# Relative-position bias in attention: added to the scores by matmul instead of multiplied into the exponentials

### What is the reference?

```python
def _L0_attn_ref(inputs, Wq, Wk, Wv, Wo, rel_emb):
    q = split_heads(inputs @ Wq)
    k = split_heads(inputs @ Wk)
    v = split_heads(inputs @ Wv)
    position_bias = compute_bias(rel_emb, qlen, qlen)
    scores = jnp.einsum('bnqd,bnkd->bnqk', q, k) + position_bias
    attn = jax.nn.softmax(scores, axis=-1)
    hidden = jnp.einsum('bnqk,bnkd->bnqd', attn, v)
    ...
    return hidden @ Wo
...
x = x + _L0_attn_ref(_layernorm(x, axis=-1), Wq, Wk, Wv, Wo, rel_emb)
x = x + _L0_ffn_ref(_layernorm(x, axis=-1), w1, w2)
```

### What was edited?

The DRAM table holds the bias itself instead of its exponential. The loaded, partition-reversed table goes straight into `m_e` or `m_o`. In the loop the bias is added in PSUM: after the two score matmuls, two matmuls with `j_sb` as weights and a 512-wide slice of the table as moving operand accumulate onto the scores. The multiplies on VectorE are gone, and the value matmuls wait for the exp.

```diff
-                                               func=AF.Exp, bias=zeroc[0:N_HEADS],
+                                               func=AF.Identity, bias=zeroc[0:N_HEADS],
...
-                r.wait("scalar", "V", r.val("V"))
                 r.wait("sync", "T", r.val("T"))
                 for side, mbuf in ((0, m_e), (1, m_o)):
                     h = 2 * hp + side
-                    ld = r.dma("sync", "dS", mpp,
+                    ld = r.dma("sync", "dS", mbuf,
                                bass.AP(tensor=g_dram.tensor, offset=h * GN,
                                        ap=[[1, 128], [1, MU]]))
-                    r.wait("tensor", "dS", ld)
-                    w = MU // 8
-                    for c in range(8):
-                        h_, tv = tinc()
-                        E("tensor", lambda T, c=c, w=w, h_=h_: T.matmul(
-                            PS[:, 2048:2048 + w], j_sb[:], mpp[:, w * c:w * (c + 1)],
-                            start=True, stop=True).then_inc(h_, 1))
-                        r.wait("scalar", "T", tv)
-                        E("scalar", lambda S, mbuf=mbuf, c=c, w=w: S.copy(
-                            mbuf[:, w * c:w * (c + 1)], PS[:, 2048:2048 + w]))
-                        sc = r.inc("scalar", "S")
-                        r.wait("tensor", "S", sc)
-                    r.wait("sync", "S", sc)
-
-                m_ready = r.val("S")
-                r.wait("vector", "S", m_ready)
+                r.wait("tensor", "dS", ld)
...
+                            off = min(max(U0 - (128 * kt - 512 * qg), 0), MU - 512)
                             E("tensor", lambda T, kt=kt, q_sl=q_sl, j=j: T.matmul(
                                 ps[2 * j], kTp[0:64, 128 * kt:128 * (kt + 1)],
-                                qTp[0:64, q_sl], start=True, stop=True,
+                                qTp[0:64, q_sl], start=True, stop=False,
                                 tile_position=(0, 0)))
+                            E("tensor", lambda T, kt=kt, q_sl=q_sl, j=j: T.matmul(
+                                ps[2 * j + 1], kTp[64:128, 128 * kt:128 * (kt + 1)],
+                                qTp[64:128, q_sl], start=True, stop=False,
+                                tile_position=(64, 0)))
+                            E("tensor", lambda T, j=j, off=off: T.matmul(
+                                ps[2 * j], j_sb[:], m_e[:, off:off + 512],
+                                start=False, stop=True))
                             h_, tv_s = tinc()
-                            E("tensor", lambda T, kt=kt, q_sl=q_sl, j=j, h_=h_: T.matmul(
-                                ps[2 * j + 1], kTp[64:128, 128 * kt:128 * (kt + 1)],
-                                qTp[64:128, q_sl], start=True, stop=True,
-                                tile_position=(64, 0)).then_inc(h_, 1))
+                            E("tensor", lambda T, j=j, off=off, h_=h_: T.matmul(
+                                ps[2 * j + 1], j_sb[:], m_o[:, off:off + 512],
+                                start=False, stop=True).then_inc(h_, 1))
...
                             sc_hist[(qg, kt)] = r.inc("scalar", "S")
-                            off = min(max(U0 - (128 * kt - 512 * qg), 0), MU - 512)
-                            r.wait("vector", "S", sc_hist[(qg, kt)])
-                            E("vector", lambda V, ewg=ewg, off=off: V.tensor_tensor(
-                                out=ewg[:, 0:512], in0=ewg[:, 0:512],
-                                in1=m_e[:, off:off + 512], op=ALU.mult))
-                            E("vector", lambda V, ewg=ewg, off=off: V.tensor_tensor(
-                                out=ewg[:, 512:1024], in0=ewg[:, 512:1024],
-                                in1=m_o[:, off:off + 512], op=ALU.mult))
-                            vv_hist[(qg, kt)] = r.inc("vector", "V")
...
-                            r.wait("tensor", "V", vv_hist[(qg, pkt)])
+                            r.wait("tensor", "S", sc_hist[(qg, pkt)])
```

### What does the profiler show before the change?

One profiled execution on the slowest core, in us unless ns is written; L12 is line 12 of the kernel. 1 busy time (PEld: TensorE's weight loads), 2 busy tenths in 40 slices (PEclk: granted clock), 3 DMA queues, 4 the chain that ended last, 5 costly groups with the idle time before them and its releaser, 6 DMA issues.

```text
span 9949.4 us, 50369 instructions; the slowest of 8 cores (9888.5 to 9949.4 us)
## 1 busy us (share of the span) xinstructions
PE 3021.0 (30%) x10652; PEld 945.6 (10%) x10652; DVE 3189.3 (32%) x4720; ACT 2177.8 (22%) x2471; POOL 85.1 (1%) x164
## 2 busy tenths in 40 slices
PE   0000003455555410023315414555555200133145
PEld 0000001111111100011102101111111000011012
DVE  0455540223222215536630111222222146266500
ACT  0000010345544300012210002544554001022100
POOL 0000000000000000000000000000000000000000
PEclk9999998677767755566657757777776655566577
DMA  3313112100000131120022222000001320300132
GB/s 67 101 59 108 58 60 51 38 21 13 13 17 21 42 112 34 33 52 23 24 61 73 69 58 46 13 17 21 13 13 31 92 71 25 59 25 21 38 80 73
DMA packets 661870, 459.69 MB, mean 46 GB/s; under 512 B 546242, under 2 KB 579140, under 8 KB 653380
## 3 DMA queue, kind: packets, MB, share of 16 engines
q1 hardware_dynamic: 652868, 447.81, 15.7%
q0 software_dynamic: 8704, 8.66, 0.8%
HBM read 209.23 MB, written 143.79 MB: 35 GB/s over the span
## 4 chain that ended last, share of the span: by engine, by line
DVE 21%; DMA 20%; ACT 18%; PE 16%; SPq 11%; issue 7%; DVEq 5%; ACTq 2%; PEldq 0%; PEld 0%; POOL 0%; POOLq 0%
SPq L103 9%; ACT AR L723 8%; PE PS L981 4%; DMA ARF<-w_in 4%; DVE qst_b L290 3%; DVEq L276 3%; DVE qst_u L298 3%; DVE qst_c L285 3%; PE PS L652 3%; SPq L106 2%; ACT qst_t L944 2%; DVE AR L312 2%; PE PS L741 2%; ACT AR L913 2%; PE PS L678 2%
## 5 line engine op out<-in xcount | busy, mean ns | idle before, releaser
L907 PE MATMUL PS<-AR 128*128 128x512 bf16 x2016 | 508.4, 419 | 2430.1 <-DMA AR<-xq_dram 1557.5
L730 DVE TENSOR_TENSOR AR<-AR 128x512 bf16<-128x512 bf16 x1024 | 435.6, 425 | 2426.4 <-ACTq L92 2426.4
L723 ACT ACTIVATE AR<-PS,neg40c 128x1024 bf16<-128x1024 f32 x1024 | 1140.2, 1113 | 319.0 <-issue 174.5
L981 PE MATMUL PS<-AR 128*128 128x512 bf16 x1984 | 455.5, 389 | 737.6 <-DMA AR<-hq_dram 676.7
L741 PE MATMUL PS<-AR 128*65 128x512 bf16 x1024 | 454.2, 444 | 461.3 <-DVEq L92 458.5
L710 PE MATMUL PS<-AR 64*128 64x512 bf16 x1024 | 452.5, 467 | 138.6 <-ACTq L92 138.6
L600 PE MATMUL PS<-AR 128*128 128x512 bf16 x448 | 138.5, 461 | 1107.9 <-DMA AR<-wv_bf 1045.4
L907 PEld LDWEIGHTS PS<-AR 128*128 128x128 bf16 x2016 | 211.1, 106 | 2727.7 <-issue 2536.5
L715 PE MATMUL PS<-AR 64*128 64x512 bf16 x1024 | 453.9, 469 | 0.0
L748 PE MATMUL PS<-AR 128*65 128x512 bf16 x1024 | 452.6, 442 | 0.0
L733 DVE TENSOR_TENSOR AR<-AR 128x512 bf16<-128x512 bf16 x1024 | 428.9, 419 | 0.0
(11 more groups left out here) (114 smaller groups left out, 3736.1 us busy)
## 6 DMA issues: line engine op xcount, KB each, us to landing
ARF<-w_in SPq DMA_DIRECT2D x64, 512.0 KB
ARF<-w_in SPq DMA_DIRECT2D x32, 1024.0 KB
xtile<-x_in SPq DMA_DIRECT2D x64, 512.0 KB
hq_dram<-AR SPq DMA_DIRECT2D x32, 1024.0 KB
AR<-g_dram SPq DMA_DIRECT2D x32, 992.0 KB
x_dram<-x1t SPq DMA_DIRECT2D x32, 512.0 KB
xtile<-x_dram SPq DMA_DIRECT2D x32, 512.0 KB
xtile<-x_dram SPq DMA_DIRECT2D x64, 256.0 KB
```

Of the source, the lines that this page charges most:

```text
L723: E("scalar", lambda S, ewg=ewg, j=j: S.activation(out=ewg[:, 0:1024], in_=PS[:, 1024 * j:1024 * (j + 1)], func=AF.Exp, bias=neg40c[:], sc ...
L730: E("vector", lambda V, ewg=ewg, off=off: V.tensor_tensor(out=ewg[:, 0:512], in0=ewg[:, 0:512], in1=m_e[:, off:off + 512], op=ALU.mult))
L907: E("tensor", lambda T, tt=tt, dc=dc, hg=hg: T.matmul(ps[hg], xqT[dc][:, 128 * tt:128 * (tt + 1)], w1qT[dc][:, 512 * hg:512 * (hg + 1)], s ...
L981: T.matmul(ps[bk], hqT[hc][:, 128 * ttl:128 * (ttl + 1)], w2qT[hc][:, 512 * dg:512 * (dg + 1)], start=(hc == 0), stop=False))
```

### How long did it take before?

| what | value |
|---|---|
| time, median of 3 | 9934.75 us (9923.43 to 9935.38) |
| profiled execution, its own time | 9951.19 us |
| its span, slowest core (core 4) | 9949.4 us |
| TensorE matmul busy | 3021.0 us (30%), 10652 matmuls |
| VectorE busy | 3189.3 us (32%) |
| ScalarE busy | 2177.8 us (22%) |
| exp, L723 | 1140.2 us, 1024 of 1113 ns |
| multiplies, L730 and L733 | 435.6 and 428.9 us, 1024 each of 425 and 419 ns |
| score matmuls, L710 and L715 | 452.5 and 453.9 us, 1024 each |
| value matmuls, L741 and L748 | 454.2 and 452.6 us, 1024 each |
| reversal matmuls, L678 | 145.9 us, 256 |
| table loads from `g_dram` | 32 of 992.0 KB |
| granted TensorE clock, loop of one head pair (2438 to 2547 us) | 0.81 |

### What did the forecast say?

The prediction took the table build as a serial chain and ScalarE as setting the loop's pace where TensorE's clock is high. Its terms summed as 9935 - 400 (build) + 15 (loop) = 9550 us, range 9460 to 9680.

### What happened to the run time?

The kernel now needs 4.3% less time.

The changed kernel takes 9501.58 us (median of 8 runs, 9491.31 to 9514.26) against 9935.06 us (8 runs): 0.9566 of the time before, 95% interval 0.9555 to 0.9576, a gain of 433 us. The time forecast was 9550 us, in a range of 9460 to 9680.

What follows compares the result with a forecast made beforehand.

Steps and rivals of the forecast that it cites:

- The two small terms of the loop: Score loop, 64 query groups: up to 1.8 us lost at each start, about 1 us gained at each end; net 0 to 50 us lost.
- The way to the other side: Score loop: TensorE stays at the low clock throughout, adding about 1065 us, for some 10,600 us; slower was given 0.05.
- the sum: Whole kernel: 9935 us before, less 400 for the table build, plus 15 for the loop, gives 9550 us.

### Why was the prediction right?

**The main cause is the table build, and it was sized right.** The forecast said that in each of the 16 head-pair passes 34 us of loading and reversing in turns would shrink to about 9 us of two loads, 25 us x 16 = 400 us, all on the path because nothing else runs there. The trace shows 523.5 us of build before and 118.9 after, 405 us. Both of the forecast's terms were a little long, 34 against an average of 32.7 and 9 against 7.4, and that cancels in the difference. With the new build alone, multiplies and all, the kernel took 9524 us against 9947; with the old build put back and the bias matmuls kept it took 9944. So the build carries the gain, and the loop's rewriting by itself shows none.

**The loop keeps ScalarE's pace.** The forecast put TensorE's turn, its own time for a tile, with two more matmuls of 512 columns at 1.31 us at the high clock, under the 1.36 us from one exp to the next. It is 1.29, and the exps still start 1.36 us apart. That the margin is thin was shown by a third bias matmul: the step became 1.51 us, the loop 142 us longer and the kernel 9689 us. A matmul itself took 0.22 us at the high level and 0.43 at the low (start to start of successive matmuls). The Trainium skill, "TensorE: Matmul & The Clock Gate", section "Back-to-back issue gap", gives for the gap of a single matmul N / 2.4 + 2.5 ns warm and N / 1.2 ns cold, 216 and 427 ns for N = 512 columns; the trace agrees with these. It does not agree with the 131 ns that the same section gives for a stream of weight loads and matmuls of 512 columns. VectorE's 864 us of multiplies lay for the most part beside ScalarE, as forecast: with the new build and neither multiplies nor bias matmuls the loop took 1650 us against 1739, so they cost it 89 us, 66 of them between the last exp of a group and the copy of its sums, and 22 between the exps, which the forecast had at nothing.

**The two small terms of the loop cancel.** The forecast was a loss of up to 1.8 us at the start of each of 64 query groups, where the clock is low and a turn takes 2.35 us, and a gain of 1 us at its end, 0 to 50 us lost in all, unless the denser work raised the clock sooner. Measured: 60 + 12 us lost up to the last exp, 1.14 us a group, and 73 us gained after it, 1.15 a group. So nothing was lost. The 1.8 us was a bound that the forecast did not work out from its rows, and its own exception came true: TensorE reached the high clock 4.5 us after the first score matmul of a pass (median of all cores) instead of 8.5. With the bias matmuls taken out again the loop was 88 us shorter, which is what they still cost there, against the 89 us of the multiplies.

**The way to the other side did not come.** It was a low clock through the whole loop, for some 10,600 us. The granted clock of a loop rose instead, from 0.81 to 0.91.

**What the sum left out.** The time came out 48 us below the forecast: 5 us in the build, 16 in the loop (none lost where 15 were counted), and two stretches that the sum did not have; the other stages gave some 5 back. Neither stretch was foreseen, and without them the time would still lie in the range. The q and k projections took 16 us less (390 to 374 us). That goes with the bias matmuls: 374 to 386 us in the three kernels that have them, 390 to 392 in the three that don't, whichever the build; of a pass's projections 5.0 us ran at the low clock after and 7.1 before. And the setup took 16 us less, though only the function of eight small activations changes there. That goes with no part of the change: a kernel with the new build and a third bias matmul had 1585 us of setup, the new build alone 1570, the kernel before 1583. There is one trace of each kernel, so this may differ from one execution to the next, and its cause stays open. These 16 us of the 433 are luck, as far as the change is concerned.

### What carries over to other kernels?

Look for a short serial stage, repeated per pass, in which two engines hand pieces to each other: here 16 steps of 1.44 us a pass, with 0.57 us of work on either side, cost 369 us over the 16 passes, where the loop's 864 us of multiplies cost 89, since most of them lay beside a busy ScalarE. If such a stage only rearranges an operand, an engine with slack in the main loop may do the rearranging there as part of an accumulation. Before adding work to that engine, work out its turn at both clock levels from rows where it doesn't wait, and compare it with the step of the engine that sets the pace: here two more matmuls a tile fitted by 0.07 us at the high clock, and a third cost the loop 142 us.

### What did the runs show of the hardware that was not expected?

More matmuls brought the high clock sooner. In the first group of a pass it came 8.5 us after the first score matmul in the kernel before and 7.6 with the new build alone (medians of 8 cores), 4.5 in the changed kernel and 5.2 with the old build put back before the bias matmuls. What TensorE did just before, reversal matmuls or 7 us of idle time, made little of that difference. With the new build and neither multiplies nor bias matmuls it came after 7.0 us: so taking the multiplies out gave 0.6 us, and the bias matmuls gave 2.5. The next head pair's projections, 32 us after the loop's end, also ran faster with the bias matmuls (23.4 against 24.4 us a pass, 374.5 and 390.4 over 16); why the loop's matmuls reach that far was not tried.

A third clock value turned up in the four kernels of the experiments and in no core of the kernels before and after: the clock records hold a level of 0.81, in stretches of up to 17 us, beside the two of 0.5 and 1. (The 0.81 of a whole loop before is a mean of those two.) They add up to 79 to 297 us a core on the cores of one die and at most 26 us on the other. It undoes the margin of the loop. In such a stretch (7581.4 to 7590.0 us, granted clock 0.81, core 2) of the kernel with two bias matmuls and the old build, the exps wait for the bias matmuls and start 1.53 us apart, not 1.36:

```profile
7584.44 1.11 ACT L731 ACTIVATE AR<-PS,neg40c 128x1024 bf16<-128x1024 f32 x1 [0.41 <-PE PS L724]
7585.97 1.11 ACT L731 ACTIVATE AR<-PS,neg40c 128x1024 bf16<-128x1024 f32 x1 [0.41 <-PE PS L724]
```

With a third bias matmul the exps start 1.79 us apart in these stretches, and without bias matmuls they keep 1.36. When the clock goes there was not tried.

Setup, with nearly the same instructions, took 1567 to 1570 us in three of the profiled kernels and 1582 to 1585 us in the other three.
